# Six expert matrices loaded up front and two in the order in which slots use them

### Which function is being tuned?

```python
def ffn(x):                      # E = 8 experts, D = 256, F = 1024
    probs = softmax(x @ Wr + br)
    gates, idx = max(probs), argmax(probs)
    xn = layernorm(x) * ln_g + ln_b
    h = relu(xn @ W1[idx] + b1[idx])
    return (h @ W2[idx] + b2[idx]) * gates

x = x + 0.5 * ffn(layernorm(x))
x = x + recurrence(layernorm(x))
x = x + 0.5 * ffn(layernorm(x))
```

### What was edited?

The loads of experts 0 to 5 of `w2` stay where they were. Those of experts 6 and 7, and that of `b2`, are issued behind the gathered rows of the first four slots; the two experts go in the order in which the slots of the first stage use them. VectorE works out this order between parts 4 and 5 of the table (`order_of_use`), and SyncE waits for it. `w1` of slot 0 is issued as soon as the table is there, ahead of the gathered rows and of the wait for the scatters. TensorE waits for the six experts at slot 0 and for one of the two at each of slots 0 and 1. Of the position lists some thirty entries move by small amounts; a few are shown.

```diff
--- before.py
+++ after.py
-LN_POW = [984, 1272, 1728, 2161]
+LN_POW = [984, 1272, 1705, 2161]
...
-R_RANKS = [[None, None, 193, 552], [6192, 7944, 9936, 11472]]
+R_RANKS = [[None, None, 216, 552], [6192, 7944, 9936, 11472]]
...
-R1_KEEP = [0, 24]
+R1_KEEP = [1, 24]
...
-LAYER_COLUMNS = 49
-EXP_LOG_A = 72
+LAYER_COLUMNS = 0
+EXP_LOG_A = 0
...
@@ -124,6 +124,9 @@
     ENTRIES = max(map(max, COUNT))
 
     TABLES = [(p, s) for p in range(FFNS) for s in range(len(COUNT[p]))]
+
+    EAGER = 6
+    LATER = E - EAGER
     W1S = 3
     WE = KD * F
 
@@ -256,7 +259,7 @@
         jump_c = sb("jump_c", [P, NC * E])
         done = sb("done", [P, E])
         row_done = sb("row_done", [P, E])
-        SEG = max(COUNT[0][0] * 3, COUNT[1][-1], 2 * max(EARLY[1])) * E
+        SEG = max(max(COUNT[0][0] * 3, COUNT[1][-1], 2 * max(EARLY[1])) * E, LATER * COUNT[0][0])
         beyond_s = sb("beyond", [P, SEG])
         jump_s = sb("jump", [P, SEG])
         slot_e = sb("slot_e", [P, ENTRIES])
@@ -264,6 +267,9 @@
         slot_v = sb("slot_v", [P, ENTRIES])
         slot_c = sb("slot_c", [P, ENTRIES])
         slot_r = sb("slot_r", [P, ENTRIES])
+
+        first_use, use_rank, later_f, later_b = slot_c[:, 0:LATER], slot_r[:, 0:LATER], slot_v[:, 0:LATER], jump_v[:, 0:LATER]
+        later = sb("later", [P, LATER], I32)
         tab_row = [sb(f"tab_row{p}", [P, SLOTS[p]], I32) for p in range(FFNS)]
         tab_b = [sb(f"tab_b{p}", [P, SLOTS[p]], I32) for p in range(FFNS)]
         tab_off = [sb(f"tab_off{p}", [P, SLOTS[p]], I32) for p in range(FFNS)]
@@ -292,6 +298,8 @@
         s_b2 = sem("output_bias_loaded")
         s_x = [sems("x_loaded", NT // TPC), sems("x_mid_loaded", NT // TPC)]
         s_w = sem("second_weights_loaded")
+        s_wl = sems("second_weights_by_use", LATER)
+        s_order = sem("order_of_second_weights")
         s_c1 = sem("pool_consts")
         s_c2 = sem("consts_ready")
         s_zero = sem("weights_zeroed")
@@ -444,6 +452,11 @@
                 sp.dma_start(routed[r].rearrange("(e q) w -> q e w", e=E)[0:P, :, :],
                              fill[:, None, :].to_broadcast([P, E, RW])).then_inc(s_fill[r], 16)
 
+            def second_weights_by_use(k):
+                eb = sp.value_load(later[0:1, k:k + 1], min_val=EAGER * FC, max_val=(E - 1) * FC)
+                sp.dma_start(w2[:, ds(eb * (WE // FC), WE)].rearrange("p (c d) -> p c d", c=FC),
+                             w2_rows[ds(eb * (F // FC), F), :].rearrange("(c p) d -> p c d", p=P)).then_inc(s_wl[k], 16)
+
             def slot_rows(p, i):
                 row = sp.value_load(tab_row[p][0:1, i:i + 1], min_val=0, max_val=E * REGION - P)
                 if i >= RING:
@@ -494,6 +507,8 @@
 
                         with has_tile(sp, used if i + W1S >= FIXED[0] else None, 0, i + RING - 3):
                             next_rows(0, i + RING - 1)
+                    if i + 2 < LATER:
+                        second_weights_by_use(i + 2)
                     if i == 3:
                         empty_rows(0)
                     if i == FIRST[0][1]:
@@ -548,17 +563,19 @@
             sp.dma_start(rb_all[:, :], router_b[None, :].to_broadcast([P, E])).then_inc(s_rb, 16)
             load_x(0, 2)
             load_parameters()
-            for e in range(N_PAR // 6, E):
+            for e in range(N_PAR // 6, EAGER):
                 second_weights(e)
             load_x(0, 3)
+
+            sp.wait_ge(s_tab, 1)
+            slot_weights(0, 0)
+            for i in range(RING - 1):
+                next_rows(0, i)
+            sp.wait_ge(s_order, 1)
+            second_weights_by_use(0)
+            slot_weights(0, 1)
+            second_weights_by_use(1)
             sp.dma_start(b2_all[:, :], b2_in.rearrange("e d -> (e d)")[None, :].to_broadcast([P, E * D])).then_inc(s_b2, 16)
-
-            sp.wait_ge(s_tab, 1)
-            next_rows(0, 0)
-            slot_weights(0, 0)
-            for i in range(1, RING - 1):
-                next_rows(0, i)
-            slot_weights(0, 1)
             slot_weights(0, 2)
 
             first_pass()
@@ -954,6 +971,40 @@
                     dve.drain()
                     v.tensor_tensor(row_done[:, :], done[:, :], e_base[:, :], ALU.add)
                     dve.drain()
+
+            def order_of_use():
+
+                n = COUNT[0][0]
+                uses = beyond_s[:, 0:LATER * n].rearrange("p (e t) -> p e t", e=LATER)
+                pairs = jump_s[:, 0:LATER * LATER].rearrange("p (e k) -> p e k", e=LATER)
+                sq = [P, LATER, LATER]
+                v.tensor_copy(slot_e[:, 0:n], tab_b[0][:, 0:n])
+                v.tensor_scalar(later_b, slot_no[:, 0:LATER], float(FC), float(EAGER * FC), ALU.mult, ALU.add)
+                dve.drain()
+                v.tensor_tensor(uses, slot_e[:, None, 0:n].to_broadcast([P, LATER, n]),
+                                later_b[:, :, None].to_broadcast([P, LATER, n]), ALU.is_equal)
+                dve.drain()
+                v.scalar_tensor_tensor(out=uses, in0=uses, scalar=-2.0 * ENTRIES,
+                                       in1=slot_no[:, None, 0:n].to_broadcast([P, LATER, n]), op0=ALU.mult, op1=ALU.add)
+                dve.drain()
+                v.tensor_reduce(first_use, uses, AX.X, ALU.min)
+                dve.drain()
+
+                v.scalar_tensor_tensor(out=first_use, in0=later_b, scalar=2.0 ** -10, in1=first_use,
+                                       op0=ALU.mult, op1=ALU.add)
+                dve.drain()
+                v.tensor_tensor(pairs, first_use[:, :, None].to_broadcast(sq), first_use[:, None, :].to_broadcast(sq), ALU.is_gt)
+                dve.drain()
+                v.tensor_reduce(use_rank, pairs, AX.X, ALU.add)
+                dve.drain()
+                v.tensor_tensor(pairs, slot_no[:, 0:LATER, None].to_broadcast(sq), use_rank[:, None, :].to_broadcast(sq),
+                                ALU.is_equal)
+                dve.drain()
+                v.tensor_tensor(pairs, pairs, later_b[:, None, :].to_broadcast(sq), ALU.mult)
+                dve.drain()
+                v.tensor_reduce(later_f, pairs, AX.X, ALU.add)
+                dve.drain()
+                v.tensor_copy(later[:, :], later_f).then_inc(s_order, 1)
 
 
             la = vec[:, V_LA:V_LA + NL]
@@ -1225,8 +1276,10 @@
             keep_counts(0, 1)
             tables(0, 0, 0)
             centre_down()
-            for part in range(1, 6):
+            for part in range(1, 5):
                 tables(0, 0, part)
+            order_of_use()
+            tables(0, 0, 5)
             moments(R1, 2, 0)
             norm(0, 0)
             norm(0, 1)
@@ -1655,8 +1708,11 @@
                     last.then_inc(m_y[p], 1)
 
             def second_expert(p, i):
-                if (p, i) == (0, 0):
-                    pe.wait_ge(s_w, 16 * E)
+                if p == 0 and i < LATER:
+
+                    if i == 0:
+                        pe.wait_ge(s_w, 16 * EAGER)
+                    pe.wait_ge(s_wl[i], 16)
                 return expert_of(pe, p, i)
 
             def second_products(p, i):
```

More of the change, by code:

```diff
@@ L22 @@
 SUB = 24
-LN_POW = [984, 1272, 1728, 2161]
[L24 to L29, removed]
+LN_POW = [984, 1272, 1705, 2161]
+LN_WIDE = [1008, 1296, 1704, 2160]
+LN_LOGITS = [4081, 5161, 6865, 8472]
+LN_KEEP_LOGITS = [1033, 1276, 1707, 2136]
+DOWN = [4080, 5162, 6864, 8473]
+KEEP_DOWN = [1032, 1278, 1706, 2160]
+LN_MOMENTS = [[984, 985], [1272, 1273], [1680, 1681], [2114, 2115]]
 LN_TRANSPOSE = [[3984, 4032], [5089, 5113], [6672, 6720], [8257, 8424]]
@@ L33 @@
 ADD = [[1443, 1465], [1776, 1800], [2380, 2401], [2784, 2786]]
[L34 to L37, removed]
+SPREAD = [[4104, 5163, 6912, 8641], [4656, 5736, 8064, 9504], [5160, 6480, 8880, 10344]]
+RESCALE = [[1032, 1299, 1730, 2209], [1153, 1440, 2016, 2377], [1297, 1632, 2210, 2592]]
+TAP = [[1034, 1320, 1752, 2232], [1176, 1440, 2016, 2379], [1277, 1656, 2233, 2592]]
+CONVOLVE = [[1033, 1300, 1752, 2211], [1176, 1442, 2040, 2378], [1298, 1656, 2256, 2594]]
 GATES = [[4248, 5328, 7056, 9048], [4800, 5832, 8256, 9552], [5232, 6673, 9144, 10488]]
 TANH = [[1080, 1322, 1755, 2280], [1200, 1464, 2064, 2381], [1321, 1658, 2281, 2640]]
-GATE_INPUT = [[1080, 1344, 1778, 2280], [1224, 1489, 2113, 2425], [1320, 1704, 2304, 2688]]
+GATE_INPUT = [[1080, 1344, 1778, 2281], [1224, 1489, 2113, 2425], [1320, 1705, 2304, 2688]]
 ROOT = [[1104, 1368, 1920, 2328], [1224, 1512, 2137, 2448], [1392, 1705, 2329, 2712]]
@@ L43 @@
 PROJECT = [[4560, 5664, 7392, 9432], [5088, 6336, 8616, 10224], [5713, 6960, 9481, 11040]]
-SQUARES = [[1128, 1416, 1921, 2376], [1272, 1608, 2161, 2544], [1418, 1752, 2378, 2760]]
+SQUARES = [[1128, 1416, 1921, 2376], [1272, 1608, 2161, 2544], [1418, 1753, 2378, 2760]]
 NORMS = [[4608, 5712, 7440, 9480], [5112, 6384, 8640, 10272], [5737, 7008, 9505, 11088]]
 RMS_ROOT = [[1152, 1417, 1922, 2377], [1274, 1609, 2162, 2568], [1419, 1754, 2380, 2761]]
```

(28 more changed lines are left out.)

### What did one profiled run look like?

One profiled execution on the slowest core, in us unless ns is written; L12 is line 12 of the kernel. 1 busy time (PEld: TensorE's weight loads), 2 busy tenths in 40 slices (PEclk: granted clock), 3 DMA queues, 4 the chain that ended last, 5 costly groups with the idle time before them and its releaser, 6 DMA issues.

```text
span 721.0 us, 15499 instructions
## 1 busy us (share of the span) xinstructions
PE 661.6 (92%) x4420; PEld 579.4 (80%) x4420; DVE 406.4 (56%) x1415; ACT 272.6 (38%) x642; POOL 173.1 (24%) x177
## 2 busy tenths in 40 slices
PE   7428999899999999999998989999899989999993
PEld 5327998799997887888777867889689979999992
DVE  7517673233355577786787677787667623333331
ACT  3114221222244568554662636644443213222220
POOL 4714334111120111123322240124212511111111
PEclk9658999899999999999999999999999999999998
DMA  9995573765564462445415436333364465553530
GB/s 283 334 378 204 175 239 119 287 223 182 161 233 159 153 206 87 141 136 175 172 54 191 150 113 259 120 111 118 133 249 137 150 228 171 177 172 129 164 134 14
DMA packets 59919, 126.51 MB, mean 175 GB/s; under 512 B 8105, under 2 KB 36660, under 8 KB 59700
## 3 DMA queue, kind: packets, MB, share of 16 engines
q1 hardware_dynamic: 53204, 108.50, 45.1%
q0 software_dynamic: 6624, 16.92, 6.5%
HBM read 106.36 MB, written 20.35 MB: 176 GB/s over the span
## 4 chain that ended last, share of the span: by engine, by line
PE 66%; DVE 13%; issue 8%; DVEq 5%; DMA 3%; POOL 3%; ACT 1%; SPq 0%; POOLq 0%; ACTq 0%
PE bank L1638 29%; PE bank L1652 29%; PE bank L1625 2%; DVE st L729 2%; POOL routed_rows L616 2%; DVEq L392 1%; DMA pay<-routed_rows 1%; PE bank L1542 1%; DVE rec L1031 1%; DVE act_t L1121 1%; DVE rec L1007 1%; PE bank L1575 1%; DMA routed_rows<-rows,dest 1%; PE bank L1549 1%; DVE y_b L1130 1%
## 5 line engine op out<-in xcount | busy, mean ns | idle before, releaser
L1638 PE MATMUL bank<-mn_t,w 128*128 128x128 f32 x2368 | 284.8, 277 | 0.1
L1652 PE MATMUL bank<-w,act_t 128*128 x1184 | 280.8, 388 | 3.4 <-issue 2.6
L1638 PEld LDWEIGHTS bank<-mn_t,w 128*128 128x128 f32 x2368 | 275.3, 193 | 7.9 <-issue 6.8
L1652 PEld LDWEIGHTS bank<-w,act_t 128*128 128x128 f32 x1184 | 222.5, 194 | 40.7 <-issue 13.0
L1364 ACT ACTIVATE mn_t<-bank,vec 128x128 f32<-128x128 f32 x152 | 61.2, 453 | 235.8 <-PE bank L1625 219.1
L1121 DVE TENSOR_SCALAR act_t<-bank,vec 128x128 f32<-128x128 f32 x296 | 83.4, 344 | 106.2 <-PE bank L1638 92.4
L1374 ACT ACTIVATE act_t<-bank,vec 128x128 f32<-128x128 f32 x296 | 84.8, 368 | 77.5 <-PE bank L1638 77.3
L625 POOL DMA_INDIRECT x_middle<-res,pay x37 | 37.5, 1014 | 219.5 <-DVE res L1137 195.0
L1130 DVE TENSOR_TENSOR y_b<-bank,b_all 128x256 f32<-128x256 f32 x74 | 31.4, 424 | 104.1 <-PE bank L1652 91.4
L625 POOL DMA_INDIRECT out_x<-res,pay x37 | 36.6, 990 | 205.0 <-DVE res L1137 166.7
L616 POOL DMA_INDIRECT routed_rows<-rows,dest x64 | 64.4, 1006 | 54.6 <-PE bank L1638 26.7
(11 more groups left out here) (200 smaller groups left out, 472.9 us busy)
## 6 DMA issues: line engine op xcount, KB each, us to landing
w<-in_L_ffn_W SPq DMA_DIRECT2D x82, 1024.0 KB
pay<-routed_rows SPq DMA_DIRECT2D x78, 130.0 KB, 2.1
rows<-in_L_attn_h SPq DMA_DIRECT2D x8, 512.0 KB, 7.1
rows<-x_middle SPq DMA_DIRECT2D x8, 512.0 KB, 4.3
routed_rows<-fill SPq DMA_DIRECT2D x2, 1040.0 KB
routed_rows<-rows,dest POOLq DMA_INDIRECT x64
b_all<-in_L_ffn_b SPq DMA_DIRECT2D x1, 1024.0 KB, 10.5
x_middle<-res,pay POOLq DMA_INDIRECT x37, 2.6
```

The lines of the kernel that those rows point to most:

```text
L1638: last = t.matmul(b_hid[half][:, c % 4 * P:(c % 4 + 1) * P], w1[i % W1S][:, k * F + c * P:k * F + (c + 1) * P], mn_t[p][i % 2][:, k * P:(k ...
L1652: last = t.matmul(b_out[i % 2], act_t[i % 2][:, c * P:(c + 1) * P], w2[:, ds(eb * (WE // FC) + c * D, D)], start=c == 0, stop=c == FC - 1)
```

### How fast was the old version?

| what | value |
|---|---|
| median of 3 runs | 721.95 us (720.92 to 726.23) |
| the profiled execution's own time | 722.69 us |
| its span | 721.0 us |
| busy, share of the span | PE 92%, DVE 56%, ACT 38%, POOL 24% |
| 0 to 40 us: PE busy | 21.7 us |
| 40 to 60 us: PE busy, granted clock | 8.87 us, 0.50 and 0.57 |
| 80 to 120 us: PE busy | 40.00 us |
| 30 to 40, 40 to 50, 50 to 60 us: DMA | 386, 379, 362 GB/s |
| 60 to 70 us: DMA | 124 GB/s |

### What was predicted before the run?

The prediction took the start to bound the gain, TensorE being busy nearly all the time from about 80 us. The second norm, from 55.13 to near 50 us, wins about 5 us: 721.95 - 5 = 717 us, range 712 to 722.

### What happened to the run time?

The kernel now needs 1.0% less time.

| what | before | after |
|---|---|---|
| median | 721.43 us (4 runs, 720.46 to 726.23) | 714.46 us (4 runs, 712.98 to 715.86) |
| ratio | | 0.9899, 95% interval 0.9874 to 0.9923 |
| the profiled execution's own time, span | 722.69, 721.0 us | 712.98, 711.2 us |

The change wins 7.0 us by the medians, 1.0%, inside the forecast range. By the ratio it lies a hair beyond 1% faster, the outcome that the prediction gave 0.26, and the interval reaches to both sides of 1%. The profiled execution of after is the fastest of its four, so the two spans, 9.8 us apart, overstate the change.

What follows compares the result with a forecast made beforehand.

Steps and rivals of the forecast that it cites:

- Where the chain is gated: Start, before about 80 us: VectorE normalises slot 1 only at 55.13 us; about 5 us won there, kept to the end.
- The wait for the scatters: Start: the last routed scatter, held until 45.1 us, was taken to sit in transfers queued behind others; no separate gain given.
- The net of 2 MB, 5.4 us: Queue before gathered rows: 2 MB second weights and 1 MB bias out, 1 MB first weight in; about 5.4 us at 377 GB/s.
- The sort at about half speed: VectorE before the first norm: of about twelve sorting instructions, about seven at 0.9 us, the rest fast; first norm near 49 us.
- The other side: VectorE issue stays at 0.9 us: sort 11 us, second norm near 57, slot 1's w1 late, about 725 us; no own chance.

### Why was the prediction right, and which terms were off?

**The main cause.** The gain comes from what is no longer queued in front of the gathered rows. With the 2 MB of second weights and the 1 MB of bias put back ahead of them, and everything else of the change kept, the kernel took 721.27 us, against 721.58 for the kernel before and 714.46 for the changed one. In that kernel the rows were issued at 45.70 us and landed 9.40 us later; in the changed one they were issued at 45.06 us and landed in 2.06 us.

The 7.0 us have two parts. With the 3 MB out and only `w1` of slot 0 put back behind the scatters, the kernel took 717.35 us, 0.9934 of the kernel before, so the bytes alone give some 5 us. The early `w1` gives the other 2 to 3 us (717.35 us against 714.42 for the kernel without the sort beside it, 2.0 us by the ratios). That part hangs on the bytes too: SyncE issued this load at 34.91 us in the changed kernel and, with the 3 MB back in front of it, only at 44.45 us.

The Trainium skill, "DMA: Bandwidth & Descriptors", section "Queues, rings and completion order", says that on each DMA engine descriptors are consumed in ring order. By that rule the rows wait for what SyncE issued before them, and the two traces agree, with 9.40 and 2.06 us. The section "Anatomy of one DMA" of the same page gives some 2.0 us of fixed cost for one DMA of the GpSimd path; the 2.06 us here belong to a load of 130 KB that SyncE issued, so they lie near that figure on another path.

**Where the chain is gated: right.** The prediction put the gain in the start, at the norm of slot 1. That norm moved from 55.13 to 48.19 us, 6.9 us, and the first product of slot 2, by the timeline of TensorE, from 73.92 to 67.63 us, 6.3 us; the medians differ by 7.0 us. Across the kernels the steps go together:

| what stood ahead of the rows or was undone | second norm, us | slot 2's first product, us | median, us | ratio to before |
|---|---|---|---|---|
| kernel before | 55.13 | 73.92 | 721.43 | 1 |
| 3 MB back ahead | 55.52 | 74.18 | 721.27 | 1.0001 |
| 2 MB of second weights back ahead | 53.14 | 71.93 | 718.92 | 0.9960 |
| `w1` of slot 0 behind the scatters | 51.04 | 69.15 | 717.35 | 0.9934 |
| old position lists | 48.63 | 70.36 | 717.14 | 0.9923 |
| 1 MB of bias back ahead | 49.10 | 69.06 | 714.82 | 0.9911 |
| without the sort | 48.19 | 67.17 | 714.42 | 0.9907 |
| changed kernel | 48.19 | 67.63 | 714.46 | 0.9899 |

The kernels with `w1` behind and without the sort ran on another chip, where the kernel before took 722.77 us. The median less the start of slot 2 is 645.8 to 648.2 us in all eight: what the start wins is kept to the end, within 1.2 us either way. The old lists leave the order of the norms, but not that of slot 2: with them the norm was early and slot 2 late, and whether this is more than one slow execution is not settled.

**The wait for the scatters: hardly moved.** The prediction took it, like the rows' landing, for a wait behind queued bytes. The last scatter landed at 44.23 us instead of 45.13; only 0.9 us of the gain can come from there.

**The net of 2 MB, 5.4 us: mis-sized.** The prediction took the early `w1` of slot 0 as 1 MB newly put in front of the rows, a cost of 2.7 us. But the chain of before went through slot 1's rows, and for these it is not new. SyncE's queue in the kernel before, 0 to 64 us:

```profile
46.27 0.36 SPq L452 DMA_DIRECT2D pay<-routed_rows  x1
47.42 0.40 SPq L459 DMA_DIRECT2D w<-in_L_ffn_W  x1
48.59 2.52 SPq L452 DMA_DIRECT2D pay<-routed_rows  x3
```

The load stood between slot 0's rows and slot 1's. So 3 MB and not 2 left the front of slot 1's rows, 8.3 us by the prediction's own 377 GB/s (an estimate), of which the norm shows 6.9. In its new place the load costs nothing that a run shows: issued at 34.9 us, it runs while SyncE waits for the scatters, and the DMA moves only 106 GB/s from 45 to 50 us. Put back behind the scatters, it delayed the second norm by 2.85 us, as slot 1's rows then queued behind it, and the time by 2 to 3 us.

**The sort at about half speed: wrong, and without consequence.** The prediction charged VectorE's small instructions 0.9 us each while the DMA is full, from the gaps of 1.2 to 1.8 us in the trace before, and let the sort and what follows delay the first norm to 49 us. The sort took 3.1 us for its twelve instructions, at 386 GB/s of DMA, and ended 11 us before the norm; without it the kernel took 714.42 us. In the kernel with all 3 MB back ahead the DMA was as full as before (382 and 379 GB/s from 30 to 50 us), VectorE showed one gap of 0.39 us there, and the time was that of the kernel before. So a full DMA alone does not make those gaps. Nor did they hold up the first norm, before which VectorE was idle for 7.76 us in the kernel before. In that trace ScalarE was late as well: it stood idle for 16.58 us until 42.38 us, where it went on at 30.98 us in the changed kernel, and TensorE waited 13.13 us for it; slot 2 began no later for it than with the 3 MB back (73.92 and 74.18 us). What made these gaps in the one trace of the kernel before stays open.

**The other side: not seen.** The 725 us needed the sort to run slowly all the way and `w1` of slot 1 to be late by it. The order was ready at 35.9 us, while SyncE came to its wait for it only after 48.7 us.

**Together.** The net bytes and the sort were both sized against the change. Each of them by itself put the second norm near 50 us (55.13 less 5.4; the first norm near 49 us behind the sort, and the second 1 us later). It came at 48.19, and 5 us became 7.0. Direction, place and mechanism were right. That the size came out so near was in part luck: the 1 MB counted too little and the room in the DMA that was not counted lie on opposite sides, 8.3 us by 3 MB against the 6.9 that the norm moved.

**Not additive.** Against the changed kernel, 2 MB of second weights back ahead cost 4.5 us (718.92 against 714.46), 1 MB of bias alone 0.4 us, within noise, both together 6.8 us. The second norm moved by 4.95, 0.91 and 7.33 us. So the bias cost the norm 0.9 us by itself and 2.4 us with the 2 MB in front. This is what one would see if there was some free room in the DMA before the rows are issued (109 GB/s from 44 to 46 us in the changed kernel) that a first small load fills; the size of that room was not tested by itself.

### What carries over to other kernels?

Look at the load that the chain waits for and count the bytes that the same queue still holds when it is issued: what is needed later than that load belongs behind it, and what is needed at the same moment belongs before the wait on which the load hangs. The time in which the issuing engine waits for something else is free room for transfers, so the last megabyte taken out of the front can be worth less than the first. Count the bytes in front of the load on which the chain hangs, not in front of the first of its kind. A slow stretch of small instructions in one trace is worth a look at who waits for it before it is priced into a change.

### What did the runs show of the hardware?

The last of the sixteen scatters, issued by GpSimd beside SyncE's full queue, took 6.30 us to land before, 5.68 us in the changed kernel, 6.30 us with the bias back ahead, 5.86 us with the second weights back ahead and 4.72 us with `w1` of slot 0 behind it. So it does not follow the bytes in order (2 MB back cost it less than 1 MB), and all that the whole change moved in it is 0.6 us, where the landing of the rows, in SyncE's own queue, went from 6.52 to 2.06 us. By the Trainium skill, "DMA: Bandwidth & Descriptors", section "Queues, rings and completion order", a DMA engine takes turns between the queues that have work. This would let a scatter pass beside much of what the other queue still holds, as these times have it; no run here tests it.

A full queue also holds the engine that issues. SyncE issued a load of 1 MB in 0.38 us at 51.19 us in the changed kernel, and took 12.94 us for five of them in the kernel before, 2.6 us each.

The granted clock was 0.67 from 30 to 40 us and 0.50, the lower of the two levels (1.2 GHz), from 40 to 50 us in the changed kernel, where TensorE was busy for 4.92 and then for 1.34 us. It was still 0.50 from 50 to 55 us, with TensorE busy throughout, came back to 0.96 in the window from 55 to 60 us, and with 3 MB back ahead only in that from 60 to 65 us (0.96). With the old position lists, it was back at 1.00 from 55 to 60 us and fell once more, to 0.66 from 60 to 65 us, after TensorE had been busy for 3.15 of the 5 us before. This kernel was 0.8 us ahead of the changed one at the eight products before its wait of 1.85 us (56.10 against 56.92), 1.2 us behind after it (59.23 against 58.03) and, after the slower stretch, 2.7 us behind at the start of slot 2.
